# One block in place of two at the start of a Perceiver layer: the first pair's context, keys and values between the input blocks

### Which function is being tuned?

```python
q = (layernorm(x) @ Wq + bq)          # x (64, 32, 256)
k = ctx @ Wk + bk                     # ctx (64, 257, 192)
v = ctx @ Wv + bv
attn = softmax(clip(q k^T / 4))       # 16 heads of 16 channels
x = x + (attn v) @ Wo + bo
x = x + self_attention(layernorm(x))
x = x + experts(layernorm(x))
```

### What does the change do?

The work at the head of the second block moves into the first one: the transposes, keys and values of pair 0, the transposes of pair 1, the first masked queries and last keys. It is set between the input blocks, and each engine's list is reordered. The loads of the first block are issued in another order, with the context of pair 0 second and the last input block at the end. The splits of the weights of keys and of values become two operations each. The matmuls of the last context tokens are regrouped by their number of rows. The banks of the input transposes swap (`xt_bank`), so that they don't meet the keys. The second block keeps its steps and its SyncE list; its engines begin with step 0. The functions of the pairs move out of the second block without an edit but for the engine as an argument.

```diff
 # SyncE, first block
-sp.dma_start(X[:, 0:4, :], x_v[:, 0:4, :]).then_inc(x_in[0], 16)
+load_x(0)
+load_context(sp, 0, 0)
+load_kv(0, xwk)
 sp.dma_start(wqraw[:], ...).then_inc(wq_in, 16)
-for b in range(1, 4):
-    sp.dma_start(X[:, 4 * b:4 * b + 4, :], ...).then_inc(x_in[b], 16)
-for k, w in enumerate((xwk, xwv)):
-    (three loads of kvraw)
+load_x(1)
+load_x(2)
+load_kv(1, xwv)
 sp.dma_start(ctxl[:], ctx[:, LAST, :]).then_inc(cl_in, 16)
-for k in range(2):
-    load_context(sp, k, k)
+load_context(sp, 1, 1)
+load_x(3)

 # TensorE, first block
-pe.wait_ge(consts, 1)
+pe.wait_ge(ident_ready, 1)
+for h in range(2):
+    transpose_low(pe, 0, 0, LOADS, h)
+for h in range(2):
+    transpose_high(pe, 0, 0, h)
 transpose_x(0)
-transpose_x(1)
+pe.wait_ge(kvk_lo, 1)
+keys(pe, 0, 0, 0)
+keys(pe, 0, 0, 1)
 pe.wait_ge(wq_lo, 1)
 project(0)
-transpose_x(2)
+for h in range(2):
+    transpose_low(pe, 1, 1, LOADS, h)
 (two transposes of the last tokens)
+transpose_x(1)
+transpose_x(2)
+last_tokens()
 project(1)
+for h in range(2):
+    transpose_high(pe, 1, 1, h)
 transpose_x(3)
 project(2)
-last_token(1, 6, 256).then_inc(left_v, 1)
-last_token(0, 7, 0).then_inc(left_k, 1)
 project(3)
+values(pe, 0, 0, 0)
+values(pe, 0, 0, 1)

 # ScalarE, first block: order
-WQh, normalise 0 1, split_x 0, normalise 2, split_x 1, split_q 0, normalise 3, split_x 2, split_q 1, KVh, CL, split_x 3, split_q 2, VLT, KL, split_q 3
+context_hi(0, part 0), KVh keys, normalise 0, context_hi(0, part 1), WQh, split_x 0, KVh values, normalise 1, keys_hi(0), normalise 2, split_q 0, context_hi(1, part 0), CL, split_x 1 2, normalise 3, VLT, KL, split_q 1, context_hi(1, part 1), split_x 3, split_q 2 3

 # TensorE, second block
-pe.wait_ge(pads, 1)
-(transposes, keys and values of pair 0, transposes of pair 1)
 def step(i, j, p):
     ...
+    if isinstance(p, int) and p == 1:
+        pe.wait_ge(pads, 1)
     scores(a, 0, p, j, 0)
```

More of the change, by code:

```diff
@@ L101, in load_context @@
                     sp.dma_start(CXh[k][:, :, x], src[:, :, P:C]).then_inc(ctx_in[k], 16)
+            NP = B // 2
+            TR = [sc(f"TR{k}", [P, 2, 3 * KT * P], f32r) for k in range(2)]
+            KR = [sc("KR0", [P, DC, 2, 2, SP_], f32r)]
+            QB = [sc("QB0", [P, 2, DC, HG, T], f32r)]
+            names = ("t_done", "t_hi", "t_lo", "k_done", "k_hi", "k_lo", "q_ready", "key_ready", "v_done", "v_evac",
+                     "s_done", "clipped", "m_free", "exp_done", "pl_copied", "pt_done", "pt_act",
+                     "pt_dve", "pv_done", "recip_done", "rst_ready", "pst_ready", "rt_done", "fin_step",
+                     "w2_in", "w2_hi", "wo_in", "wo_hi", "pads", "k_crossed", "v_crossed", "pt_crossed", "m_copied", "t_crossed")
@@ new lines, in perceiver_kernel @@
+            (t_done, t_hi, t_lo, k_done, k_hi, k_lo, q_ready, key_ready, v_done, v_evac, s_done, clipped,
+             m_free, exp_done, pl_copied, pt_done, pt_act, pt_dve, pv_done, recip_done, rst_ready, pst_ready,
+             rt_done, fin_step, w2_in, w2_hi, wo_in, wo_hi, pads, k_crossed, v_crossed, pt_crossed, m_copied, t_crossed) = (sem(n, cross) for n in names)
+            psK, psP, psS, psO, psM = (pb[:, 0, :], pb[:, 1, :]), (pb[:, 2, :], pb[:, 3, :]), (pb[:, 4, :], pb[:, 5, :]), pb[:, 6, :], (pb[:, 0, 0:DC * P], pb[:, 1, 0:DC * P])
@@ new lines, in perceiver_kernel, with reach, queries @@
+            psT = pb[:, 7, :]
+            LOW, HIGH = slice(0, 2 * KT * P), 2 * KT * P
+            CHANNELS = ((LOW, psT), (slice(HIGH, HIGH + KT * P), psT[:, 0:KT * P]))
+            def reach(eng, s, value):
+                if not isinstance(value, int) or value > 0:
+                    eng.wait_ge(s, value)
+            def queries(pool, b, k):
+                reach(pool, s_done, (b - 1) * 2)
+                for part, q in enumerate((QTh, QTl)):
+                    src = q[:, :, bass.ds(b * T, T)].bitcast(f32).unsqueeze(2).broadcast_to([P, DC, HG, T])
+                    msk = half_mask[:].unsqueeze(1).unsqueeze(3).broadcast_to([P, DC, HG, T])
+                    last = nc.gpsimd.tensor_tensor(QB[k][:, part], src, msk, ALU.mult)
+                last.then_inc(q_ready, 1)
@@ new lines, in last_keys, with context_hi @@
+            def last_keys(pool, p, k):
+                reach(pool, s_done, (p - 1) * 4)
+                src = KL[:, bass.ds(p * 2, 2), :, :].bitcast(f32).rearrange("p x c h -> p c h x")
+                for c in range(DC):
+                    last = nc.gpsimd.tensor_copy(KR[k][:, c, :, :, LAST:S].rearrange("p h x o -> p h (x o)"), src[:, c])
+                last.then_inc(key_ready, 1)
+            def context_hi(act, n, k, part):
+                cols, ps = CHANNELS[part]
+                act.wait_ge(t_done, n * 2 + part + 1)
+                nc.scalar.activation(TR[k][:, 0, cols], ps, ACT.Copy).then_inc(t_hi, 1)
@@ new lines, in keys_hi, with context_lo @@
+            def keys_hi(act, n, k):
+                act.wait_ge(k_done, n + 1)
+                reach(act, s_done, (n - 1) * 4)
+                for c in range(DC):
+                    nc.scalar.activation(KR[k][:, c, 0, :, 0:LAST], psK[c].rearrange("p (x n) -> p x n", x=2), ACT.Identity,
+                                         bias=bk[:, c:c + 1]).then_inc(k_hi, 1)
+            def context_lo(dve, n, k, part):
+                cols, ps = CHANNELS[part]
+                dve.wait_ge(t_hi, n * 2 + part + 1)
+                nc.vector.tensor_tensor(TR[k][:, 1, cols], ps, TR[k][:, 0, cols].bitcast(f32), ALU.subtract).then_inc(t_lo, 1)
@@ new lines, in keys_lo, with transpose_low @@
+            def keys_lo(dve, n, k, c):
+                dve.wait_ge(k_hi, n * 2 + c + 1)
+                nc.vector.scalar_tensor_tensor(KR[k][:, c, 1, :, 0:LAST], psK[c].rearrange("p (x n) -> p x n", x=2), bk[:, c:c + 1],
+                                               KR[k][:, c, 0, :, 0:LAST].bitcast(f32), ALU.add, ALU.subtract).then_inc(k_lo, 1)
+            def transpose_low(pe, n, k, loads, h):
+                if h == 0:
+                    pe.wait_ge(ctx_in[k], loads)
+                    reach(pe, t_lo, n * 2)
+                else:
+                    pe.wait_ge(t_crossed, n * 2 + 1)
+                apart(pe)
+                for x in range(2):
+                    for t in range(KT):
+                        o = (x * KT + t) * P + 64 * h
+                        last = nc.tensor.transpose(psT[:, o:o + 64], CXl[k][ROWS[h], x, t, :], ident[ROWS[h], ROWS[h]])
+                last.then_inc(t_done if h else t_crossed, 1)
@@ new lines, in transpose_high @@
+            def transpose_high(pe, n, k, h):
+                if h == 0:
+                    pe.wait_ge(t_lo, n * 2 + 1)
+                else:
+                    pe.wait_ge(t_crossed, n * 2 + 2)
+                apart(pe)
+                for t in range(KT):
+                    o = t * P + 64 * h
+                    last = nc.tensor.transpose(psT[:, o:o + 64], CXh[k][ROWS[h], t].rearrange("p x c -> p (x c)"), ident[ROWS[h], ROWS[h]])
+                last.then_inc(t_done if h else t_crossed, 1)
@@ new lines, in perceiver_kernel, with keys @@
+            PASSES = ((0, 0), (0, 1), (1, 0))
+            KV = (KVh, KVl)
+            def keys(pe, n, k, phase):
+                if phase == 0:
+                    pe.wait_ge(t_lo, n * 2 + 2)
+                else:
+                    pe.wait_ge(k_crossed, n + 1)
+                for m, (w, t) in enumerate(PASSES):
+                    for h in ((0, 1), (1, 0))[phase]:
+                        c = h ^ phase
+                        last = nc.tensor.matmul(psK[c], KV[w][ROWS[h], 0, 0, c * P:c * P + P], TR[k][ROWS[h], t, LOW],
+                                                start=(phase, m) == (0, 0), stop=False, skip_group_check=True)
+                for m, (w, t) in enumerate(PASSES):
+                    for h in ((0, 1), (1, 0))[phase]:
+                        c = h ^ phase
+                        last = nc.tensor.matmul(psK[c][:, h * KT * P:h * KT * P + KT * P], KV[w][ROWS[h], 0, 1, c * P:c * P + P],
+                                                TR[k][ROWS[h], t, HIGH:HIGH + KT * P], start=False, stop=(phase, m) == (1, 2),
+                                                skip_group_check=True)
+                last.then_inc(k_done if phase else k_crossed, 1)
@@ new lines, in value_low @@
+            def value_low(k, kt, swapped):
+                for m, (w, t) in enumerate(PASSES):
+                    for h in range(2):
+                        x = h ^ swapped
+                        o = (x * KT + kt) * P
+                        last = nc.tensor.matmul(psP[x][:, D * kt:D * kt + D], TR[k][ROWS[h], t, o:o + P], KV[w][ROWS[h], 1, 0, :],
+                                                start=(swapped, kt, m) == (1, 0, 0), stop=(swapped, kt, m) == (0, KT - 1, 2),
+                                                skip_group_check=True)
+                return last
@@ new lines, in value_high, with values @@
+            def value_high(k, kt):
```

(185 more changed lines are left out.)

188 lines of the change are left out of this document (57 added, 131 removed).

### What does the profiler show before the change?

One profiled execution on the slowest core, in us unless ns is written; L12 is line 12 of the kernel. 1 busy time (PEld: TensorE's weight loads), 2 busy tenths in 40 slices (PEclk: granted clock), 3 DMA queues, 4 the chain that ended last, 5 costly groups with the idle time before them and its releaser, 6 DMA issues. The chain is left out here.

```text
span 688.1 us, 26183 instructions
## 1 busy us (share of the span) xinstructions
PE 633.1 (92%) x9178; PEld 530.3 (77%) x9178; DVE 507.0 (74%) x1547; ACT 421.8 (61%) x1152; POOL 302.9 (44%) x550
## 2 busy tenths in 40 slices
PE   2978999999999999999998689969999999999996
PEld 2857888888889888888886578757777777777774
DVE  5726677677677677777676488567889898898973
ACT  3527788788788787788787266533445444553432
POOL 5112644444544444544443424123565445645533
PEclk9979999999999999999999799998999999999999
DMA  7061211211211211211200000000000000000000
GB/s 216 1 183 48 57 45 40 53 30 46 53 43 41 53 31 45 53 45 39 53 8 2 18 0 0 2 2 1 9 17 8 8 8 8 15 8 8 8 17 16
DMA packets 46561, 23.06 MB, mean 34 GB/s; under 512 B 20864, under 2 KB 46016, under 8 KB 46528
## 3 DMA queue, kind: packets, MB, share of 16 engines
q1 hardware_dynamic: 46464, 22.62, 12.2%
q0 software_dynamic: 64, 0.00, 0.1%
HBM read 20.51 MB, written 2.10 MB: 33 GB/s over the span
## 5 line engine op out<-in xcount | busy, mean ns | idle before, releaser
L572 ACT ACTIVATE PR<-SC,neg_max 128x257 f32<-128x257 f32 x256 | 128.3, 512 | 0.0
L631 DVE TENSOR_SCALAR_CACHE_REDUCE SC<-pb 128x257 f32<-128x257 f32 x256 | 98.1, 421 | 37.2 <-PE pb L805 37.2
L487 POOL COPY PL<-PR 128x4 f32<-128x4 f32 x64 | 12.3, 192 | 157.8 <-ACT PR L572 157.8
L805 PE MATMUL pb<-KR,QB 64*128 64x258 f32 x768 | 80.1, 301 | 0.0
L637 DVE COPY PTs<-pb 128x512 f32<-128x512 f32 x64 | 44.0, 687 | 39.9 <-PE pb L819 39.9
L819 PE MATMUL pb<-ident,PR 64*128 64x64 f32 x1024 | 58.3, 228 | 6.4 <-issue 1.5
L819 PEld LDWEIGHTS pb<-ident,PR 64*128 64x128 f32 x1024 | 45.8, 138 | 17.9 <-issue 16.7
L805 PEld LDWEIGHTS pb<-KR,QB 64*128 64x128 f32 x768 | 59.0, 186 | 0.2 <-issue 0.2
L1511 ACT ACTIVATE weighted<-pb,gw 128x256 f32<-128x256 f32 x64 | 26.8, 472 | 50.9 <-PE pb L938 50.9
L622 DVE SCALAR_TENSOR_TENSOR KR<-pb,bk,KR 128x512 fp32r<-128x512 f32 x64 | 47.7, 747 | 11.4 <-ACT KR L554 11.4
L768 PE MATMUL pb<-KVh,TR 64*128 64x256 f32 x512 | 56.1, 294 | 0.0
(11 more groups left out here) (245 smaller groups left out, 1913.4 us busy)
## 6 DMA issues: line engine op xcount, KB each, us to landing
CXl<-in_ctx_dram SPq DMA_DIRECT2D x64, 128.0 KB, 2.5
CXh<-in_ctx_dram SPq DMA_DIRECT2D x64, 64.0 KB, 2.4
X<-in_x_dram SPq DMA_DIRECT2D x4, 512.0 KB, 8.4
OT<-in_L_ffn_w_dram SPq DMA_DIRECT2D x16, 128.0 KB, 2.1
out_dram<-X SPq DMA_DIRECT2D x16, 128.0 KB, 1.7
QT<-n_L_ffn_w_shared_in_dram SPq DMA_DIRECT2D x1, 512.0 KB, 6.8
QT<-in_L_ffn_w_shared_dram SPq DMA_DIRECT2D x1, 512.0 KB, 7.1
wqraw<-in_L_xattn_Wq_dram SPq DMA_DIRECT2D x1, 256.0 KB, 3.7
```

Of the source, the lines that this page charges most:

```text
L572: nc.scalar.activation(PR[k][:, g, :], SC[k][:, g, :], ACT.Exp, bias=neg_max[k][:, g:g + 1], scale=-1.0, accum_out=sums[par][:, g, k:k + 1 ...
L631: nc.vector.tensor_scalar(SC[k][:, g, :], psS[r][:, 0:S], -CLAMP, CLAMP, ALU.max, ALU.min, accum_out=neg_max[k][:, g:g + 1]).then_inc(clip ...
L805: last = nc.tensor.matmul(psS[h][:, 0:SP_], q, KR[k][ROWS[h], c, kb, x, :], start=m == 0, stop=m == 2)
```

### How fast was the old version?

| what | value |
|---|---|
| time, median of 3 runs | 690.63 us |
| the profiled execution: time | 689.9 us |
| the profiled execution: span | 688.1 us |
| granted TensorE clock, mean of the span | 0.979 |
| busy TensorE (PE) | 633.1 us, 92% |
| busy VectorE (DVE) / ScalarE (ACT) / GpSimd (POOL) | 74% / 61% / 44% |

### What was expected?

TensorE, busy for 277.33 of 280 us, was taken as the bound. Pair 2's transposes 3.6 us sooner, less 2 to 4 us for the clock, plus about 1 us for splits: about 2 us gained, 688.6 us (683.5 to 693.5).

### What happened to the run time?

The edit cost 0.6% of the run time.

The changed kernel takes 695.4 us (median of 15 runs, 693.1 to 696.39) against 690.99 us before (the median of 15 runs too); the ratio is 1.006, with a 95% interval of 1.0047 to 1.0074. The forecast was 688.6 us. The profiled execution took 696.39 us, the longest of its runs.

The account below looks back on a forecast made before the run.

Parts of the forecast that it names:

- The wait for the context of pair 2: Second block, step 0: TensorE reaches pair 2's transposes some 4 us in and waits about 10 us, to 52.3 us.
- The length of the first block: First block: moved work of 6 to 7 us, mostly paid for; second block begins at about 38.5 us.
- The cold restart: After the second block's wait: clock falls, half rate takes 2 to 4 us off gain; splits give about 1 us back.
- From the start to the end: From 66 to 346 us TensorE is busy 277.33 of 280 us; the start's gain or loss reaches the end almost unchanged.
- The other side: Strongest case against a gain: merged first block ends at 43 us, clock's restart costs 4.5 us, giving about 695 us.

### Why was the prediction wrong?

The main cause: the change cleared 14.5 us of work from the head of the second block, but that work had hidden the loads of the weights that SyncE issues ahead of the context of pair 2. TensorE came to the transposes of pair 2 at 48.03 us, the context was there at 59.57 us, and so 11.54 us of the 14.5 came back as a wait. The 3 us that stayed, and 0.4 us that the first scores and keys took less, were less than the 7.07 us by which the first block grew. With the context of pair 2 issued ahead of the weights and that of pair 3 behind the first two of them, and nothing else altered, the changed kernel took 684.58 us and not 695.4 us; the same edit in the kernel before left it at 692.48 us beside 691.3 us. Of these 10.8 us 9.35 us are the shorter wait, more than the 4.4 us of the loss: but for the wait the change would have gained about 1% at best (684.58 us beside 691.3 us), and with it it lost 0.6%.

*The wait for the context of pair 2* was forecast, with its cause: TensorE would reach the transposes some 4 us into the second block and wait about 10 us, until 13.8 us after the block's begin. This was right. It reached them 3.5 us into the block, waited 11.54 us, and went on 15.0 us after the begin. Of these 15.0 us SyncE took 9.58 us to issue the fourteen loads ahead and 3.19 us to issue the four of the context, and the last of these was there 2.24 us later; no run shows what the issuing alone costs and what the full DMA engines do. The 1.2 us beyond the forecast lie in the issuing, which took 8.28 us before. The Trainium skill, in the section "Queues, rings and completion order" of "DMA: Bandwidth & Descriptors", says that each DMA engine takes a queue's descriptors in the order of its ring. The trace fits this and doesn't show the single engines: the last of the large weights, issued at 48.03 us, took 7.4 us to land, and the context behind it, issued from 54.14 us on, was there at 59.57 us.

*The length of the first block* is the step that failed: it grew by 7.07 us where the forecast had about 1 us. The prediction took the moved work at 6 to 7 us of TensorE, mostly paid for by a start some 6 us earlier, and set the begin of the second block at 38.5 us, between 36 and 42 us. It began at 44.56 us in the profiled execution and at 43.05 to 43.37 us in three runs with edits that leave the first block's list of work as it is or add six matmuls to it. The 6 us between 38.5 us and 44.56 us are nearly all of the 6.8 us between the forecast 688.6 us and the measured 695.4 us. The timeline of TensorE in the first block of the changed kernel, in its main pieces, shows where they lie:

```profile
6.61 0.66 PE L174 MATMUL pb<-ident,CXl 64*128 64x64 f32 x4 [6.61 <-DMA CXh<-in_ctx_dram]
7.41 0.66 PE L174 MATMUL pb<-ident,CXl 64*128 64x64 f32 x4
10.69 0.44 PE L186 MATMUL pb<-ident,CXh 64*128 64x64 f32 x2 [2.62 <-DVE TR L157]
...
13.56 1.22 PE L201 MATMUL pb<-TR,KVh 64*128 64x512 f32 x4
...
17.17 0.28 PE L206 MATMUL pb<-TR,KVl 64*128 64x256 f32 x2
...
24.72 0.27 PE L532 MATMUL pb<-CL,KVh 128*128 128x64 f32 x1 [1.40 <-DVE CL L475]
...
28.40 0.79 PE L521 MATMUL pb<-xTh,WQh 128*128 128x512 f32 x1
...
33.69 0.79 PE L186 MATMUL pb<-ident,CXh 64*128 64x64 f32 x4
...
35.26 0.48 PE L521 MATMUL pb<-xTh,WQh 128*128 128x512 f32 x1
...
41.53 0.51 PE L216 MATMUL pb<-KVh,TR 64*128 64x256 f32 x4
...
43.99 0.28 PE L216 MATMUL pb<-KVl,TR 64*128 64x256 f32 x2
...
45.19 0.65 PE L201 MATMUL pb<-TR,KVh 64*128 64x512 f32 x4
```

TensorE starts at 6.61 us, 5.7 us earlier than before, as forecast. But the moved work takes 10.7 us and not 6 to 7: the transposes of pair 0 about 1.5 and 1.0 us, its keys 3.9 us (13.56 to 17.45), the transposes of pair 1 about 0.8 us for each of their two kinds, the values of pair 0 2.7 us (41.53 to 44.27). And the early start buys a wait of 2.62 us between the two kinds of transposes of pair 0, since ScalarE and VectorE have to split the first before the second may overwrite their bank. 10.7 and 2.6 less 5.7 us is 7.6 us, beside the 7.07 us by which the block grew.

The rest of the block took 24.6 us, and 25.2 us before, but not because nothing changed in it. For a fall of the granted clock to 0.50, from about 27 to 33 us, the prediction had no term, and by these rows it cost some 3.2 us: the last tokens took 3.7 us (24.72 to 28.40) beside 2.9 us in the run with the context moved, where the clock fell only behind them, and the projection of the second input block took 5.3 us (28.40 to 33.69) beside some 2.9 us for the third, from 35.26 us on. Against this, transposes and a projection that ran at half rate at the head before now ran at the full one. That run's begin at 43.15 us, 1.41 us sooner, goes with its shorter fall, from about 28 to 31 us. This account is read from the timelines; no run changed the moved work alone or kept the clock up.

The early pieces ran at about half the rate: four matmuls of 512 columns for the keys took 1.22 us at 13.56 us and 0.65 us at 45.19 us. TensorE's first work ran so before the change too (eight transposes of 128 columns took 1.94 us at 12.33 us and 1.03 us at 21.34 us), so an estimate at the full clock doesn't hold for work that is put at the very start.

*The cold restart.* The prediction took 2 to 4 us off for the clock that falls in the wait, and gave 1 us back. The clock did fall, to 0.50, and was back between 63 and 65 us, but from the transposes of pair 2 to the first product of attention weights and values the two together cost 0.44 us. This term, 1 to 3 us of loss on balance, was too large by 0.6 to 2.6 us, which hid part of the error in the first. The Trainium skill, in "HAM oscillation — how this bites in real kernels" of "TensorE: Matmul & The Clock Gate", describes this restart at half the rate after a wait for a DMA; the trace agrees on the fall (0.50 from 55 to 60 us).

*From the start to the end* the forecast was that what the start gains or loses reaches the end almost unchanged. Through the loop over the pairs this was right: the two profiled executions lie 4.08 us apart at the first product of attention weights and values, and 4.18 us at the last transposes of a context (355.18 and 359.36 us). Behind the loop it was not: their spans differ by 6.6 us (694.7 - 688.1), and in the stretch behind the loop the granted clock was lower in the changed kernel's execution, as these windows show, before and after:

```profile
380.00:400.00 20.00, 12.79 (x132) 10.45 (x132) 10.23 (x27) 6.83 (x12) 7.26 (x13) 0.74 0.05 16
```

```profile
384.00:404.00 20.00, 12.05 (x131) 9.80 (x131) 9.97 (x27) 6.82 (x13) 7.63 (x14) 0.66 0.05 16
```

The kernel before with the context moved shows such a difference without a slower start: its last transposes of a context come at 354.95 us, 0.23 us sooner than without the edit, and its span is 2.6 us longer (690.7 us). So executions differ by 2 us and more behind the loop, also where the start is no slower, and that the 4.08 us lie so close to the 4.4 us between the medians is in part luck.

*The other side* was named as a first block that ends at 43 us, with a time of about 695 us. It ended at 44.56 us and the time was 695.4 us, though the cold restart, taken at 4.5 us there, cost 0.44 us together with what it was set against. That the sum met the measured time is luck in its terms.

### What carries over to other kernels?

Before a stage is shortened, list the loads that it hides, in the order of their queue, and ask when the first one that the next stage needs will land, the time to issue the ones ahead of it included (here 9.58 us for fourteen); if bulk loads that nobody needs soon stand ahead of it, move them behind it in the same change. Work that is moved to the very beginning should be sized by rows of that stretch, at the rate that TensorE has there, and with the waits of its own chain of transposes and splits. An earlier start of an engine pays only for what the engine can then do without a wait.

### What was not expected of the hardware?

The granted clock fell in the middle of the first block, where the records show TensorE busy. The window of the changed kernel, and two rows of one that had the context moved:

```profile
26.00:35.00 9.00, 8.85 (x35) 7.08 (x35) 5.24 (x17) 3.49 (x8) 3.24 (x8) 0.62 0.00 0
```

```profile
27.00:28.00 1.00, 1.00 (x9) 0.96 (x9) 0.96 (x6) 0.00 (x0) 0.23 (x1) 0.98 0.00 0
28.00:29.00 1.00, 1.00 (x3) 0.74 (x3) 0.89 (x3) 0.00 (x0) 0.96 (x1) 0.50 0.00 0
```

TensorE had done transposes of 64 and 128 columns since about 20.4 us and then 24 matmuls of 64 columns for the last tokens. In the kernel before, the same 24 matmuls stood from 29.1 to 32.7 us, behind projections of 512 columns, and the clock stayed at 1.00. In the profiled changed kernel TensorE also stood idle from about 23.3 to 24.7 us between the two, but six matmuls of 512 columns in that gap did not keep the clock up. In the profiled changed kernel the clock stood at 0.50 from about 27 to 33 us, in the three runs that added the six matmuls, moved the context ahead of the weights, or both, only from about 28 to 31 us. What sets the fall and its length stays open.

The windows give the granted clock as 1.00 from 10 to 20 us, before and after the change, though the matmuls there ran at half the rate until about 20 us before and about 16 us after: in the kernel before, successive matmuls of 512 columns began 0.43 us apart at 18 us and 0.23 us apart at 23 us. The windows from 10 to 20 us, before and after (the clock is the third number from the right):

```profile
10.00:20.00 10.00, 6.92 (x24) 5.67 (x25) 9.09 (x35) 4.29 (x9) 4.95 (x10) 1.00 0.63 170
```

```profile
10.00:20.00 10.00, 9.10 (x47) 7.20 (x48) 8.83 (x27) 5.17 (x10) 4.71 (x10) 1.00 0.59 172
```

The rate of the first work is read from the spacing of the matmuls and not from the clock's column.
